# A fusion block with mixture-of-experts tail on Trainium2: dense products in fp32, norms scaled in the turning product, orders written per engine

## The edit

- The block's dense products (projections, MLP, gate) take fp32 operands straight from the loaded weights: two products over 128 and 64 features a tile instead of five over fp16 parts. The attention's score products and the experts keep their fp16 parts.
- A norm multiplies by its gain and centres on DVE, and is scaled by the row's deviation in the matmul that turns the tile, against a diagonal matrix; its shift is added as a column when the turned tile leaves PSUM.
- The attention's projection is taken on turned data and added in PSUM; residuals and biases are added in PSUM by matmuls.
- The orders of the steps are written out per engine, and softmax rounds alternate with linear rounds. Each sample has six pixel buffers of its own in the experts' memory; the biases of the experts are split once and loaded from a small DRAM buffer.
- The first parts of the expert weights are still cut by ACT; the second parts are all cut by DVE. The second layer of the ten further tiles reads the expert's weights in place, by an index held in a register of PE, instead of a copy.

The core of the diff:

```diff
-        wqkv = block_w.take("wqkv", [128, 4, 2, 3 * D], fp16)
-        wproj = block_w.take("wproj", [128, 4, D], fp16)
-        wsout = block_w.take("wsout", [128, 4, D], fp16)
-        wout = block_w.take("wout", [128, 4, D], fp16)
-        wm1 = block_w.take("wm1", [128, 4, HID], fp16)
-        wm2 = block_w.take("wm2", [128, 2, NJ * D], fp16)
+        wqkv = block_w.take("wqkv", [128, 2, 2, 3 * D])
+        wproj = block_w.take("wproj", [128, 2, D])
+        wsout = block_w.take("wsout", [128, 2, D])
+        wout = block_w.take("wout", [128, 2, D])
+        wm1 = block_w.take("wm1", [128, 2, HID])
+        wm2 = block_w.take("wm2", [128, NJ, D])
...
-        LENGTHS = dict(reduce=1.2, patches=1.0, tokens=4.0, norm0=2.0, norm1=4.0, norm1b=2.5, x_T=1.5, qk=4.0, values=3.5,
-                       scores=4.0, probs=5.0, ssm=4.0, ao_split=1.5, ao_T=1.5, so_T=3.0, so_out=3.0, norm2=1.2, proj=3.5,
-                       sum_T=1.5, out=3.5, norm3=1.0, norm3b=1.5, x2_T=1.5, mlp=2.2, norm4=2.0, z=2.5, z_T=1.5, gate=3.0)
-        BEHIND = {("reduce", 0): 13.0, ("so_T", None): 9.0, ("mlp", 3): 6.0}
...
+        ORDERS = dict(
+            pe=(
+                "0.tok.0 0.tok.1 0.tok.2 0.T.0 0.qk.4 0.qk.5 1.tok.0 0.qk.0 0.qk.1 0.qk.6 1.tok.1 0.qk.7 0.v.0 0.v.1 1.tok.2 0.v.2 "
+                "0.skt.0 0.sc.0 1.T.0 0.pa.0 0.pb.0 1.qk.4 1.qk.5 1.qk.0 1.qk.1 1.qk.6 1.qk.7 1.v.0 1.v.1 1.v.2 0.at.0 1.skt.0 0.ste.0 "
+                "1.sc.0 0.qk.2 0.qk.3 1.pa.0 0.ssm.0 1.pb.0 0.sum.0 0.oT.0 1.at.0 1.ste.0 0.sc.1 1.qk.2 1.qk.3 0.pa.1 1.ssm.0 0.pb.1 "
+                "1.sum.0 1.oT.0 0.at.1 0.soT.0 1.sc.1 0.ssm.1 1.pa.1 0.sum.1 0.oT.1 1.pb.1 0.sc.2 1.at.1 1.soT.0 0.pa.2 1.ssm.1 0.pb.2 "
+                "1.sum.1 1.oT.1 0.at.2 0.soT.1 1.sc.2 0.ssm.2 1.pa.2 1.pb.2 0.sum.2 0.oT.2 1.at.2 1.soT.1 0.T.1 1.ssm.2 0.proj.0 "
+                "0.soT.2 1.sum.2 0.T.2 1.oT.2 1.T.1 0.so2.0 1.proj.0 1.soT.2 0.outb.0 1.T.2 0.T.3 1.so2.0 0.out.0 1.outb.0 1.T.3 0.T.4 "
+                "1.out.0 0.hid.0 0.yeb.0 0.hid.1 0.sec.0 0.hid.2 1.T.4 0.sec.1 1.hid.0 0.hid.3 0.sec.2 1.yeb.0 1.hid.1 1.sec.0 1.hid.2 "
+                "1.sec.1 0.hid.4 0.sec.3 0.hid.5 0.sec.4 0.sec.5 1.hid.3 1.sec.2 1.hid.4 1.sec.3 1.hid.5 1.sec.4 0.T.5 1.sec.5 0.gate.0 "
...
+            dve=(
+                "0.red.0 0.red.3 0.pat.0 0.red.1 0.red.4 0.pat.1 0.red.2 0.red.5 0.pat.2 0.ln.0 0.cen.0 0.dia.0 0.ym.0 1.red.0 0.eB.0 "
+                "1.red.3 1.pat.0 0.el.0 1.red.1 0.el.1 1.red.4 1.pat.1 0.lo.0 1.red.2 0.lo.1 0.el.2 1.red.5 1.pat.2 0.el.3 0.ko.0 "
+                "0.sko.0 1.ln.0 1.cen.0 1.dia.0 0.sko.1 0.nm.0 1.eB.0 0.nc.0 1.ym.0 0.low.0 0.low.1 1.el.0 1.el.1 1.lo.0 0.low.2 1.lo.1 "
+                "1.ko.0 1.el.2 1.sko.0 1.el.3 0.low.3 1.sko.1 0.st.0 1.nm.0 1.nc.0 0.lo.2 0.lo.3 0.ko.1 0.att.0 0.nrm.0 1.st.0 0.nm.1 "
+                "1.lo.2 0.nc.1 1.lo.3 1.ko.1 1.att.0 1.nrm.0 0.nrs.0 1.nm.1 0.att.1 1.nc.1 0.nrm.1 0.nm.2 0.nc.2 1.nrs.0 1.att.1 "
+                "1.nrm.1 0.nrs.1 1.nm.2 1.nc.2 0.att.2 0.nrm.2 1.nrs.1 0.eB.1 1.att.2 0.nrs.2 0.low.4 0.low.5 1.nrm.2 0.eB.2 0.low.6 "
+                "1.eB.1 0.low.7 0.low.8 0.ln.2 0.cen.2 1.nrs.2 0.dia.2 0.low.9 1.eB.2 0.low.10 0.eB.3 0.low.11 0.low.12 1.ln.2 1.cen.2 "
+                "1.dia.2 0.ln.3 0.cen.3 0.dia.3 1.eB.3 0.rh.0 0.eB.4 0.low.13 0.low.14 1.ln.3 1.cen.3 1.dia.3 0.low.15 0.low.16 1.rh.0 "
+                "0.low.17 0.low.18 1.eB.4 0.low.19 0.low.20 0.low.21 0.low.22 0.low.23 0.low.24 0.low.25 0.low.26 0.low.27 0.ln.4 "
...
-        POOL_KINDS = ("wide", "rest", "rows")
-        on_pool = [k >= NPQ and kind in POOL_KINDS for k, (kind, *_) in enumerate(all_pieces)]
...
-            def load_x(s, h):
-                m = s.n * NH + h
-                if m >= NXIN:
-
-                    of = samples[(m - NXIN) // NH]
-                    sp.wait_ge(of.x_read, (m - NXIN) % NH + 1)
-                sp.dma_start(xin[:, m % NXIN, :], x_v[s.n, h // 3, h % 3, :, :]).then_inc(s.x_loaded[m % NXIN], 16)
+            def load_x(s):
+                for g in range(3):
+                    for h in (g, 3 + g):
+                        sp.dma_start(s.xin[h][:, :], x_v[s.n, h // 3, h % 3, :, :]).then_inc(s.x_loaded[h], 16)
...
-            def token_major(o, k_xT, t, w, c, bias, start=True):
-                parts = terms(lambda r0, r1, m: k_xT[r0:r1, m, t * P:(t + 1) * P], lambda r0, r1, m: w[r0:r1, m, c])
-                mm(o, ones[:, :], brow[:, bias:bias + c.stop - c.start], start=start, stop=False, skip_group_check=True)
-                for i, (a, b) in enumerate(parts):
-                    ins = mm(o, a, b, start=False, stop=(i == 4), skip_group_check=True)
-                return ins
-
-            def feature_major(o, k_xT, w, c):
-                parts = terms(lambda r0, r1, m: k_xT[r0:r1, m, :], lambda r0, r1, m: w[r0:r1, m, c])
-                for i, (a, b) in enumerate(parts):
-                    ins = mm(o, b, a, start=(i == 0), stop=(i == 4))
-                return ins
...
+            def transposed(s, k):
...
+                    from_ = (s.ao, s.so)[k - 1].rearrange("p t h e -> p t (h e)")
+                if k == 3:
+                    a, b = s.at(("TA", k)), s.at(("TB", k))
+                else:
+                    a, b = open_tile(s, ("TA", k)), open_tile(s, ("TB", k))
+                for o, rows, c, name in ((a, 128, slice(0, DA), ("TA", k)), (b, DB, slice(DA, D), ("TB", k))):
+                    for t in range(T):
+                        cols_t = o[0:rows, t * P:(t + 1) * P]
+                        if k in (0, 3, 4):
+                            ins = mm(cols_t, from_[:, t, c], s.diag[:, t, :], start=(t == 0 and k != 3), stop=(t == T - 1), skip_group_check=True)
+                        else:
+                            ins = nc.tensor.transpose(cols_t, from_[:, t, c], ident[0:P, 0:P])
+                    ins.then_inc(s.fullsem(name), 1)
...
+            def token_major(s, name, x_T, w, bias, opens):
+                for pair, (t0, t1) in enumerate(PAIRS):
+                    o = open_tile(s, (name, pair)) if opens else s.at((name, pair))
+                    for t in range(t0, t1):
+                        o_t = o[0:P, (t - t0) * D:(t - t0 + 1) * D]
+                        if opens:
+                            mm(o_t, ones[:, :], brow[:, bias:bias + D], start=(t == t0), stop=False, skip_group_check=True)
+                        for chunk, (k, xT) in enumerate(((128, x_T[0]), (DB, x_T[1]))):
+                            ins = mm(o_t, xT[:, t * P:(t + 1) * P], w[0:k, chunk, :], start=False, stop=(chunk == 1), skip_group_check=True)
+                    ins.then_inc(s.fullsem((name, pair)), 1)
+
...
+            def opened_with(s, name, bias, residual):
                 for pair, (t0, t1) in enumerate(PAIRS):
                     o = open_tile(s, (name, pair))
+                        o_t = o[0:P, (t - t0) * D:(t - t0 + 1) * D]
+                        mm(o_t, ones[:, :], brow[:, bias:bias + D], start=(t == t0), stop=False, skip_group_check=True)
+                        mm(o_t, ident[0:P, 0:P], residual[:, t, :], start=False, stop=False, skip_group_check=True)
...
+            def proj(s, _):
+                a, b = wait_xT(s, 1)
+                pe.wait_ge(weight_loaded["wproj"], 32)
+                for name, rows, c in ((("TA", 3), 128, slice(0, DA)), (("TB", 3), DB, slice(DA, D))):
+                    o = open_tile(s, name)[0:rows, 0:L]
+                    mm(o, wproj[:, 0, c], a, start=True, stop=False, skip_group_check=True)
+                    mm(o, wproj[0:DB, 1, c], b, start=False, stop=False, skip_group_check=True)
...
             def second_layer(i):
-                w = w2_of(weights_of(i))
+                whole = wexp[min(i, NE - 1)]
                 if i >= NE:
-                    pe.wait_ge(spare_w2, i - NE + 1)
+
+                    if i == NE:
+                        pe.wait_ge(which_ready, 1)
+                    expert = pe.value_load(which_i[0:1, i - NE:i - NE + 1], min_val=0, max_val=NE - 1)
+                    whole = wexps[:, bass.ds(expert, 1), :].rearrange("p e c -> p (e c)")
+                w = w2_of(whole)
...
+            def cen(s, k):
+                g = {0: 0, 2: 1, 3: 2}[k]
+                dve.wait_ge(gain_loaded[g], 16)
                 for t in range(T):
+                    ins = V.scalar_tensor_tensor(s.xn[:, t, :], LN_SOURCE[k](s, t), s.mv[:, t, 0:1], gains[:, g, :], ALU.subtract, ALU.mult)
+                    if k and t:
+                        ins.then_inc(s.readsem(({2: "so2", 3: "x2"}[k], t - 1)), 1)
+                if k == 0:
+                    ins.then_inc(s.centred, 1)
+
+            def dia(s, k):
+                if k == 0:
+                    dve.wait_ge(setup, NSETUP)
+                dve.wait_ge(s.rstd_ready, {0: 1, 2: 2, 3: 3}[k])
                 for t in range(T):
+                    ins = V.tensor_scalar(s.diag[:, t, :], ident[0:P, 0:P], s.rstd[:, 0, t:t + 1], None, ALU.mult)
```

(86 more changed lines are left out.)

1227 lines of the change are left out of this document (502 added, 725 removed), and 14 rows, old and new, of tables (TILES, act, dve, pe).

## What the kernel has to compute

```python
pooled = x.reshape(B, 12, 14, 16, 14, 16).sum(axis=(3, 5))          # image 224 x 224, patches 16 x 16
h = concat(einsum('bcij,ce->bije', pooled, cw), txt)                 # (B, 324, 192)
x = layernorm(h); xn = ln(x, ln1_g, ln1_b)
qkv = xn @ attn_qkv_w + attn_qkv_b                                   # 12 heads of 16
scores = where(outside a causal window of 64, -10000, q k^T / 4)
ao = (softmax(scores) @ v) @ attn_proj_w + attn_proj_b
q2, k2, v2 = split(xn @ ssm_qkv_w + ssm_qkv_b); q2, k2 = elu(.) + 1.0001
so = (q2 . cumsum(k2 v2)) / (q2 . cumsum(k2) + 1e-4)                 # causal linear attention
so = ln(so @ ssm_out_w + ssm_out_b, ssm_ln_g, ssm_ln_b)
x2 = x + (ao + so) @ out_w + out_b
h = h + x2 + gelu(ln(x2, lnm_g, lnm_b) @ mlp_w1 + mlp_b1) @ mlp_w2 + mlp_b2
z = layernorm(h); gate = z @ Wg + bg                                 # 8 experts, the best two
h = h + sum over the two of score * (gelu(z @ W1[e] + b1[e]) @ W2[e] + b2[e])   # 192 -> 768 -> 192
```

## Where the time went without the edit

| what | value |
|---|---|
| three runs, median (lowest to highest) | 411.84 us (410.01 to 416.59) |
| profiled execution, span of the slowest core (the run's own time is not listed apart) | 410.5 us |
| spans of the eight cores | 400.5 to 410.5 us |
| mean granted TensorE clock, die 0 and die 1 | 0.784, 0.754 |
| busy: PE, DVE, POOL, ACT | 249.9, 227.3, 162.8, 146.7 us |

### One profiled run, no edit

The page is one execution under the profiler, slowest core; times in us unless marked ns, Lnnn a source line. Parts: engine busy times, 40 slices in busy tenths (PEclk is TensorE's granted clock), DMA queues, the critical chain, the costliest instruction groups (busy, mean ns, idle before and its releaser), DMA issues. The chain is left out here.

```text
span 410.5 us, 7669 instructions; the slowest of 8 cores (400.5 to 410.5 us)
## 1 busy us (share of the span) xinstructions
PE 249.9 (61%) x3052; PEld 189.7 (46%) x3052; DVE 227.3 (55%) x510; ACT 146.7 (36%) x276; POOL 162.8 (40%) x185
## 2 busy tenths in 40 slices
PE   0030595987865977776585599620405988877660
PEld 0020443545744746654353356520305888877550
DVE  2548469237126252543938676567656966786520
ACT  1032153253421401240240547621333756655430
POOL 6610052462308020320403535345153566676533
PEclk9999996799786556655855559955555999999995
DMA  8798012005102200220022132340351233322311
GB/s 180 140 217 179 2 42 56 2 3 147 50 2 63 74 0 4 78 60 0 13 66 57 41 95 71 75 128 0 94 156 39 51 48 55 55 41 37 53 20 19
DMA packets 21603, 25.79 MB, mean 63 GB/s; under 512 B 4268, under 2 KB 16816, under 8 KB 21568
## 3 DMA queue, kind: packets, MB, share of 16 engines
q1 hardware_dynamic: 18112, 21.18, 20.8%
q0 software_dynamic: 3456, 4.13, 6.9%
HBM read 22.37 MB, written 2.93 MB: 62 GB/s over the span
## 5 line engine op out<-in xcount | busy, mean ns | idle before, releaser
L548 POOL TENSOR_TENSOR wexps<-stage,wexps 128x576 f16<-128x576 f32 (+2 forms) x32 | 47.1, 1490 | 51.8 <-ACT wexps L1236 51.8
L844 POOL DMA_INDIRECT out_dram<-yg,row_out x18 | 34.2, 1898 | 29.5 <-DMA out_dram<-yg,row_out 14.0
L869 PE MATMUL banks<-ident,z 108*128 108x108 f16 x108 | 11.3, 287 | 54.5 <-DVE z L1411 54.5
L869 PEld LDWEIGHTS banks<-ident,z 108*128 108x128 f16 x108 | 9.0, 139 | 56.7 <-DVE z L1411 37.5
L1703 DVE TENSOR_TENSOR he<-he,he 128x384 f16<-128x384 f32 x36 | 19.8, 559 | 18.9 <-ACT he L1341 18.8
L835 POOL DMA_INDIRECT xg<-z_rows,row_in x18 | 22.5, 1252 | 16.9 <-DVE row_in L1647 5.5
L1241 ACT ACTIVATE xT<-banks 128x972 f16<-128x972 f16 x10 | 9.8, 980 | 46.3 <-PE banks L869 46.3
L781 POOL TENSOR_SCALAR rstd<-mv 108x3 f32<-108x3 f32 x10 | 2.8, 280 | 58.3 <-DVE mv L1384 58.3
L1288 ACT ACTIVATE prob<-banks 108x1800 f32<-108x1800 f32 x6 | 10.0, 1672 | 41.0 <-PE banks L992 41.0
L1236 ACT ACTIVATE wexps<-stage 128x768 f16<-128x768 f32 (+1 forms) x32 | 23.2, 756 | 2.4 <-DMA stage<-in_L_ffn_W_dram 2.3
L904 PE MATMUL banks<-cwrep,prob 112*108 112x192 f32 (+1 forms) x24 | 8.2, 531 | 23.1 <-DVE prob L1433 23.1
(11 more groups left out here) (243 smaller groups left out, 700.7 us busy)
## 6 DMA issues: line engine op xcount, KB each, us to landing
xin<-in_x_dram SPq DMA_DIRECT2D x12, 392.0 KB, 6.9
stage<-in_L_ffn_W_dram SPq DMA_DIRECT2D x16, 288.0 KB, 3.3
stage<-in_L_ffn_W_dram SPq DMA_DIRECT2D x8, 384.0 KB, 3.5
stage<-in_L_ffn_W_dram SPq DMA_DIRECT2D x16, 192.0 KB, 3.5
z_rows<-z SPq DMA_DIRECT2D x2, 324.0 KB
stage<-in_L_attn_mlp_w_dram SPq DMA_DIRECT2D x2, 288.0 KB, 3.4
out_dram<-hx SPq DMA_DIRECT2D x2, 243.0 KB
stage<-in_L_attn_mlp_w_dram SPq DMA_DIRECT2D x1, 384.0 KB, 4.0
```

The source lines that it names most:

```text
L548: engine.tensor_tensor(dst[1], stage[slot_of[k]][r, 0:n], dst[0][r], ALU.subtract).then_inc(done, 1)
L844: pool.indirect_dma_start(out=out, out_offset=rows_of(row_out, i), in_=yg[i % NYG][:, :], in_offset=None, compute_op=ALU.add).then_inc(add ...
L869: ins = nc.tensor.transpose(o[:, part * L + t * P:part * L + (t + 1) * P], s.x16[:, t, part * DA:(part + 1) * DA], ident16[0:P, 0:P])
```

## Timing with the edit

Change in run time: -8.7%.

The changed kernel takes 373.14 us (median of four runs, 369.78 to 374.09) against 413.07 us before (four runs, 410.01 to 416.59): a ratio of 0.9134, with a 95% interval of 0.9041 to 0.9226. The profiled execution took 373.33 us; its slowest core spans 371.5 us. In some executions one die runs a few per cent slower at a lower clock, whatever the kernel, so the ratios leave these out.

A forecast was written before the change was run, and what follows sets the result against it. Before the expert tiles it took no single engine as the bound, but chains crossing PE, DVE, ACT and POOL. Its terms: 411.8 - 12 (start) - 14 (middle) - 10 (end) + 2 (fp32) = 378 us, range 352 to 404 us.

The forecast's parts named there:

- the price of a tile: Dense output tile: five fp16 products 1.1 us near half clock; two fp32 products 0.75 us at full, 1.5 at half clock.
- The "nothing": All dense tiles: fp32 products add nothing to 8 us of path, taken as 2 us.
- no single engine is the bound: Before the expert tiles: the block ends near 300 us in chains that cross PE, DVE, ACT and POOL.
- The start: First 40 us, where PE does almost nothing: shared pixel ring and queued small loads removed, 12 us off.
- the ring of pixel buffers: Start: the shared ring of three pixel buffers is removed, part of the 12 us.
- the small loads: Start: small loads queued between sample 0's pixels are removed, part of the 12 us.
- The middle: Splits, affine halves of norms and residual additions leave DVE's path; alternating rounds let one sample fill the other's waits: 14 us.
- The end: Two DVE waits in the last norms, a bias cut and the splits of z go: 10 us, with the earlier cuts.
- two waits of DVE in the last norms: End: waits of 2.79 and 3.16 us go, part of the 10 us.
- a bias cut of 1.70 us: End: this cut behind the last gate goes, part of the 10 us.
- The tail: Last 105 us, of gathers, expert products and scatter-adds: keep their shape.
- The strongest way to the other side: DVE in fixed order, 28 of 32 cuts before the last norm, and half-clock fp32 outweigh the gains: 424 us.

The follow-up runs named there:

- short products: Changed kernel with dense products over 2-byte views of the same operands, five a tile (three in the MLP's second layer), low parts left out: 327.03 us, 0.7989.

## Afterwards

### Why the total was nearly right and the steps were not

The prediction was 378 us, in a range of 352 to 404, and the time is 373.14 us. The range held, but its terms didn't: what the change removes was set at less than half of its worth, and what it adds at a twentieth.

**The main cause of the outcome.** The change takes about 86 us off the kernel and the fp32 products put 46 us back. By stretches, in the median over the cores, the 86 us are some 16 at the start, 32 in the attention, 3 in the MLP, 27 at the end and 7 in the expert tail. With the dense products run as five short ones, and all else of the change in place, the kernel took 327.03 us, 0.799 of the kernel before [0.791, 0.807]; with the fp32 products 373.14 us, 0.913 [0.904, 0.923]. PE's busy time of the dense products rose from 77.2 to 133.0 us on the slowest core (from 77.4 to 118.9 us in the median over the eight; the rest is a lower clock on that core), and PE, 61% busy before, is 86% busy now and carries 70% of the chain of waits.

**The step that failed: from the price of a tile to the price of all.** The prediction had an output tile of 192 columns at 1.1 us as five fp16 products, and at 1.5 us as two fp32 ones, both at half clock. Then it set fp32 at nothing to 8 us of path, and took 2. Its own two prices say more: 0.4 us on 1.1 is 36%, and on 77.2 us of dense products that is 28 us of PE, to be had from the page before. The "nothing" seems to come from setting the fp32 price at full clock (0.75 us) against the fp16 price at half clock.

The 1.5 us was itself right by luck. It came from a row of 12 fp32 records with 4.5 us of busy time, read as 12 products at full clock. They are six products, since each fp32 product leaves two records, and they ran at the lower level: their records start every 0.320 us, and in the changed kernel those of the same products start every 0.320 us at the lower level and every 0.163 us at the upper. Two misreadings, each by a factor of two, cancel.

Measured at the lower level, a tile takes 1.88 us as two fp32 products and 1.22 us as five fp16 ones. By busy time the output projection is 11.6 us (7.7 before), and the MLP's second layer 17.8 us (12.9 as short products).

By the Trainium skill, FP8 and Floating Point Precision, section TensorE Precision Notes, a true fp32 product makes four passes through the array. The trace agrees in part: in the MLP's second layer a record of 192 columns comes every 0.320 us at the lower of the clock's two levels. Two such records are 0.64 us, which is also what four passes of 192 columns come to at 1.2 GHz, an estimate from that page. In the projections a record takes 0.45 us for the same 192 columns (16 in 7.23 us), so there the measured price is above four passes.

**Second failed step: no single engine is the bound.** The prediction said so of the time before the expert tiles. It held for the kernel before and was carried over to the one after. The same change that makes PE's work dearer also removes its waits, so the price of PE's work turns into time. In the attention stretch PE was idle for 37.5 of 158 us before and for 10.4 of 156 us after; between 180 and 200 us it was busy for 20.00 of 20 us, and so it stays up to 260 us. Without the residual's identity products (10.7 us of PE) the stretch around the output projection and the MLP fell by 11.3 us, one for one. The kernel's total didn't move (372.65 against 373.14 us): in that profiled execution the attention was 8 us longer, with the clock rising late on four cores instead of two, and the tail 5 us longer. The stretch speaks for PE as the bound there, the total doesn't.

**The start: 12 us predicted, 17 measured.** The place was right, and the cause was half told. The prediction named the ring of pixel buffers and the small loads. With the order of the first loads and DVE's order of the pixel reductions both put back in the changed kernel, it took 385.0 us, 11.9 more. In that order reductions of sample 1, waiting for pixels, stood ahead of the last steps of sample 0's first norm: in the kernel before the norm was half done at 31.1 us and finished from 39.82 us on. That is a fault of DVE's order as much as of the loads; the two weren't run apart. The other 5 us come with the ring itself, the norm's form or POOL's cuts, and stay open.

**The middle: 14 us predicted, 32 measured in the attention** (153.7 to 121.8 us with the short products), of which fp32 gave back 21. The prediction's place and direction were right. Fp16 splits put back on DVE, in the kernel with short products, cost 8.2 us in all, 4.8 of them here. Softmax rounds ahead of linear ones, in the kernel with short products, cost 6.7 us, 3.9 of them here, with intervals that just touch; in the changed kernel itself 2.6 us, which can't be told from nothing. So the alternation seems to pay where PE has room, and little or nothing beside fp32. Some 23 of the 32 us remain unseparated.

**The end: 10 us predicted, 27 measured.** The prediction took two waits of DVE in the last norms (2.79 and 3.16 us) as waits, and saw a bias cut of 1.70 us behind the last gate. Neither was read to its end. The first were DVE instructions slowed by POOL: a scaling of one tile took up to 3.27 us while POOL cut a weight beside it, and 0.37 us without. With POOL's cuts on DVE, the kernel before took 404.28 us, 0.986 of its time [0.982, 0.991], 6.5 us less, and this stretch was 4 us shorter. By the Trainium skill, SBUF — State Buffer, section Who interferes with whom, some DVE operations lock a pair of ports that DVE shares with GpSimd, and the loser is blocked outright; these rows agree, as in both norms the three scalings end 0.4 us behind POOL's three cuts (271.44 and 271.03 us, 288.08 and 287.67 us). The bias cut took 1.70 us beside a cut on POOL (0.35 us where POOL rested), and it mattered for what queued behind it: z was made at 289.8 us and its store left SyncE's queue at 301.19 us, behind loads that waited for the cut. With more cuts done early, in the MLP, this stretch lost another 7 us, but the MLP's gained them, so the kernel took 405.63 us. There the last store of z left as soon as z was made (287.93 and 287.7 us), and the stretch was still 16 us longer than the changed kernel's. The trace has these 16 us in DVE's order: the second sample's last norm begins 16.3 us after the MLP's last product, behind the first sample's z and gate, and in the changed kernel it begins as that product ends. No run changed that order alone.

**The tail: "keeps its shape".** It lost 6 us (104.3 to 98.2). Its cause was not tried.

**The strongest way to the other side** was 424 us, with DVE held up by the cuts and fp32 at half clock. Its first half didn't come: with all second parts of the cuts on it, DVE's busy time fell from 227.3 to 190.8 us, and the same move in the kernel before made that one faster. Its second half came: most dense fp32 products of the slowest core ran at the lower level, and fp32 cost 46 us.

Two errors of opposite sign made a good total, and that is luck: what the change removes was set at 36 us and is 86, what it adds at 2 and is 46. Had the fp32 term alone been right, the forecast would have been 422 us, and on the wrong side.

### What to carry to other kernels

Before pricing an instruction by a row of the profile, count the code's instructions against the row's: busy time divided by records is a price a record, not a price a product. Compare two prices at the same level of the clock only, and multiply their difference by all the work it stands for before calling it small. When a change both removes an engine's waits and makes its work dearer, ask what the bound will be once the waits are gone, and price the work as time there. Read a long DVE row beside what POOL does in the same microseconds, and a late store beside what stands ahead of it in its queue.

### What the runs showed of the hardware that was not expected

The clock's rise differs between cores with the same work. In the changed kernel the q and k products of the second sample run at twice the pace on core 5 as on core 4. Core 4's chain of waits has 16 records of them in 10.79 us; core 5's timeline:

```profile
58.27 5.93 PE L783 MATMUL banks<-xT,wqkv 128*128 128x324 f32 x16
```

That is 0.37 against 0.67 us a record, the upper and the lower of the two levels (2.4 and 1.2 GHz). The upper level began at 37 us on core 5, at 71 to 74 us on five cores and at 101 to 102 us on cores 0 and 4, so the attention stretch took 129, 141 to 144 and 155.5 us. PE was busy for 20.00 of 20 us between 60 and 80 us on core 4, where the products still came at the lower pace. By the Trainium skill, TensorE: Matmul & The Clock Gate, section What's actually happening, the clock goes by how busy the array has been recently; by that rule core 4 should have been at the upper level, and its trace shows the lower pace until 98 us. What sets the moment stays open. With fp32 a late rise costs more: the spans of the eight cores run from 347.8 to 371.5 us with it and from 309.7 to 325.0 us with short products. The medians of the stretches differ by 36 us between these two kernels, and the times, which are those of the slowest core, by 46.

The clock line of the profile's page can mislead here: core 4's record of the clock begins at 102 us, and the slices ahead of it print 9, full level. The kernel before has the same: on its slowest core the record begins at 50.2 us, and the fp32 products of 20 to 24 and 46 to 50 us, printed as full level, ran at the lower. The pace of the matmuls (0.67 us a record of 324 columns at the lower level, 0.37 at the upper) is what tells the true level.
